# Attention over item lists, fp32: tiles of 64 batches on 2 partitions each, and products on eight 64x32 tiles of the array

## What was changed

A tile holds 64 batches, 2 partitions to a batch and 100 items to a partition, so a run is 25,600 bytes; there are 32 tiles of keys and 32 of values, with two buffers for each kind. Each product is split by rows of the array: 64 rows (32 batches) by 32 columns, two row tiles by four column tiles, with one PSUM bank for each row tile, so a tile has 200 products and the kernel 6,400 where it had 3,200. The query and the placed mask of a tile go into one PSUM bank (`prepare`), the mask with 2 products of 100 columns for a tile where it had 4 of 50. GpSimd multiplies 30 of 100 items where it had 12 of 50. The softmax goes tile by tile. The denominators come from the sums of weights directly, without a spread of them on GpSimd. ScalarE's program takes the exponentials of tile n+1 behind the evacuation of tile n. The first tile of keys comes in two halves; the last tile of keys is loaded ahead of the last three tiles of values, and the one before it ahead of the last four; the last tile of values comes in three pieces of 50, 25 and 25 items.

```diff
-    PARTS = 4
+    PARTS = 2
     TB = P // PARTS
     LI = L // PARTS
 
-    RT, ST, GR = 4, 2, 2
+    RT = 2
     ROUNDS = B // (TB * RT)
-    LEAD = 3
-
-    PI = 12
-
-    COLS = 4
+    TILES = RT * ROUNDS
+
+
+    ROWS, COLS = 2, 4
+    RP = P // ROWS
+    CB = TB // ROWS
+
+    SLOTS = 2
+    SI = LI // SLOTS
+
+    PI = 30
+
+    PIECES = [(0, 50), (50, 75), (75, 100)]
     SQ = 32
     SCALE = float(D) ** -0.5
     MASKED = 100000000.0
 
-    assert COLS * TB == P and RT * TB == P and RT * LI <= 512 and ROUNDS * P == B
+    DC = 256
+
+    assert COLS * CB == P and RT * TB == P and ROUNDS * P == B and D + LI <= 512
...
-        spread = sb("spread", [P, RT, LI, TB])
-        sum_spread = sb("sum_spread", [P, RT, TB])
+        query_sb = sb("query_sb", [P, RT, D])
+        dots = sb("dots", [P, RT, LI])
+        scores = sb("scores", [P, RT, LI])
+        peak = sb("peak", [P, RT, SQ])
+        peak_t = sb("peak_t", [P, RT, SQ])
+        batch_peak = sb("batch_peak", [P, RT, SQ // PARTS])
+        shift = sb("shift", [P, RT, SQ])
+        weights = sb("weights", [P, RT, LI])
+        weight_sum = sb("weight_sum", [P, RT])
+        spread = sb("spread", [P, RT * SLOTS, SI, CB])
         recip = sb("recip", [P, 1])
-        crossed = sb("crossed", [P, 2, D])
+        credit = sb("credit", [P, 2])
+        crossed = sb("crossed", [P, RT, ROWS, D])
...
+        prep = [ps("prep0"), ps("prep1")]
+
+        cross = [ps("cross0", ROWS * 512), ps("cross1", ROWS * 512)]
+        mixed_ps, out_ps = ps("mixed_ps"), ps("out_ps")
...
-            def load_keys(r, j, first):
-
-                if not first:
-                    sp.wait_ge(summed, RT * (r - 1) + j + 1)
+            def load_keys(n_r, j, first):
...
+                if not first:
+                    sp.wait_ge(summed, RT * (n_r - 1) + j + 1)
                 sp.dma_start(key_sb[j][:, :, :].rearrange("p i d -> p (i d)"),
-                             keys_v[RT * r + j]).then_inc(keys_in[j], 16)
-
-            def body(r, first, left):
+                             keys_v[RT * n_r + j]).then_inc(keys_in[j], 16)
+
+            def free_values(r, j, first):
+
+                if not first:
+                    sp.wait_ge(cross_ready, RT * (r - 1) + j + 1)
+
+            def load_values(r, j, first):
+                free_values(r, j, first)
+                sp.dma_start(value_sb[j][:, :], values_v[RT * r + j]).then_inc(values_in[j], 16)
+
+            def body(r, first):
                 for j in range(RT):
-                    if j + LEAD < RT:
-                        load_keys(r, j + LEAD, first)
-                    elif left:
-                        load_keys(r + 1, j + LEAD - RT, False)
-
-                    if not first:
-                        sp.wait_ge(cross_ready, RT * (r - 1) + j + 1)
-                    sp.dma_start(value_sb[j][:, :], values_v[RT * r + j]).then_inc(values_in[j], 16)
-
-            load_keys(0, 0, True)
+                    load_values(r, j, first)
+                    load_keys(r + 1, j, False)
...
+            half = LI // 2 * D
+            sp.dma_start(key_sb[0][:, 0:LI // 2, :].rearrange("p i d -> p (i d)"),
+                         keys_v[0, :, 0:half]).then_inc(half_key_in, 16)
             sp.dma_start(mask_raw[:, 0, :], mask_v[:, 0, :]).then_inc(mask_in, 16)
-            load_keys(0, 1, True)
+            sp.dma_start(key_sb[0][:, LI // 2:, :].rearrange("p i d -> p (i d)"),
+                         keys_v[0, :, half:]).then_inc(keys_in[0], 16)
             sp.dma_start(target_sb[:, HEAD:, :], target_rest).then_inc(target_rest_in, 16)
             sp.dma_start(wv_sb[:, :], w_value).then_inc(wv_in, 16)
-            load_keys(0, 2, True)
+            load_keys(0, 1, True)
             sp.dma_start(mask_raw[:, 1:, :], mask_v[:, 1:, :]).then_inc(mask_rest_in, 16)
-            rounds(sp, body)
+            body(0, True)
+            with sp.Fori(1, ROUNDS - 2) as r:
+                body(r, False)
+
+            last = ROUNDS - 1
+            for j in range(RT):
+                load_keys(last, j, False)
+                load_values(last - 1, j, False)
+            load_values(last, 0, False)
+            free_values(last, 1, False)
+            for n, (i0, i1) in enumerate(PIECES):
+                sp.dma_start(value_sb[1][:, i0 * D:i1 * D],
+                             values_v[TILES - 1, :, i0 * D:i1 * D]).then_inc(pieces_in[n], 16)
...
             def spread_weights(r, j, first):
-                k, h = j // ST, j % ST
                 pool.wait_ge(exps_ready, RT * r + j + 1)
                 if not first:
                     pool.wait_ge(cross_ready, RT * (r - 1) + j + 1)
-                nc.gpsimd.tensor_tensor(
-                    spread[:, j, :, :], weights[:, k, h, :].unsqueeze(2).to_broadcast([P, LI, TB]),
-                    own[:, :].unsqueeze(1).to_broadcast([P, LI, TB]), ALU.mult).then_inc(spread_ready, 1)
-                if h == ST - 1:
-                    if not first:
-                        pool.wait_ge(denom_ready, r)
+                for s in range(SLOTS):
                     nc.gpsimd.tensor_tensor(
-                        sum_spread[:, ST * k:ST * (k + 1), :],
-                        weight_sum[:, k, :].unsqueeze(2).to_broadcast([P, ST, TB]),
-                        own[:, :].unsqueeze(1).to_broadcast([P, ST, TB]),
-                        ALU.mult).then_inc(sums_spread, 1)
+                        spread[:, SLOTS * j + s, :, :],
+                        weights[:, j, s * SI:(s + 1) * SI].unsqueeze(2).to_broadcast([P, SI, CB]),
+                        own[:, :].unsqueeze(1).to_broadcast([P, SI, CB]), ALU.mult).then_inc(spread_ready, 1)
 
             def body(r, first, left):
 
-                multiply(r, 2)
+                multiply(r, 1)
                 spread_weights(r, 0, first)
-                multiply(r, 3)
-                spread_weights(r, 1, first)
                 if left:
                     multiply(r + 1, 0)
...
             dve.wait_ge(peak_clear, 1)
+            dve.wait_ge(half_key_in, 16)
...
+            def tile(r, j, first):
+                n = RT * r + j
+                dve.wait_ge(keys_in[j], 16 * (r + 1))
+
+                dve.wait_ge(query_copied, n + 1)
+                nc.vector.tensor_tensor(key_sb[j][:, PI:, :], key_sb[j][:, PI:, :],
+                                        prep[j][:, 0:D].unsqueeze(1).to_broadcast([P, LI - PI, D]),
+                                        ALU.mult).then_inc(multiplied, 1)
+                dve.wait_ge(multiplied, n + 1)
+                dve.wait_ge(first_multiplied, n + 1)
+                nc.vector.tensor_reduce(out=dots[:, j, :], in_=key_sb[j][:, :, :],
+                                        axis=AX.X, op=ALU.add).then_inc(summed, 1)
+                dve.wait_ge(summed, n + 1)
+
+                if not first:
+                    dve.wait_ge(exps_ready, RT * (r - 1) + j + 1)
+                nc.vector.scalar_tensor_tensor(
+                    out=scores[:, j, :], in0=dots[:, j, :], scalar=SCALE,
+                    in1=prep[j][:, D:D + LI], op0=ALU.mult, op1=ALU.add).then_inc(masked, 1)
+                dve.wait_ge(masked, n + 1)
+                nc.vector.tensor_reduce(out=peak[:, j, 0:1], in_=scores[:, j, :],
+                                        axis=AX.X, op=ALU.max).then_inc(peaked, 1)
+                dve.wait_ge(peaked, n + 1)
+                nc.vector.transpose(peak_t[:, j, :], peak[:, j, :]).then_inc(turned, 1)
+                dve.wait_ge(turned, n + 1)
+                nc.vector.tensor_reduce(out=batch_peak[:, j, :],
+                                        in_=peak_t[:, j, :].rearrange("p (m o) -> p m o", o=PARTS),
+                                        axis=AX.X, op=ALU.max, negate=True).then_inc(grouped, 1)
+                dve.wait_ge(grouped, n + 1)
+                nc.vector.transpose(shift[:, j, :],
+                                    batch_peak[:, j, :].unsqueeze(2).to_broadcast([P, SQ // PARTS, PARTS])
+                                    ).then_inc(shift_ready, 1)
+
+            def body(r, first):
+                tile(r, 0, first)
+                if not first:
+                    invert(r - 1)
+                tile(r, 1, first)
+
+            body(0, True)
+            with dve.Fori(1, ROUNDS) as r:
+                body(r, False)
...
+            def evacuate(r, j, first):
+                act.wait_ge(cross_ready, RT * r + j + 1)
+                if not first:
+                    act.wait_ge(picked, RT * (r - 1) + j + 1)
+                nc.scalar.copy(crossed[:, j, :, :],
+                               cross[j][:, :].rearrange("p (g x) -> p g x", g=ROWS)[:, :, 0:D]
+                               ).then_inc(cross_copied, 1)
...
-            def make_query(r, k, first):
-                pe.wait_ge(target_spread, GR * r + k + 1)
-                if not first:
-                    pe.wait_ge(multiplied, RT * (r - 1) + ST * (k + 1))
-                for t in range(ST):
```

(212 more changed lines are left out.)

200 lines of the change are left out of this document (53 added, 147 removed).

## What the kernel has to compute

```python
B, L, D = (512, 200, 64)     # the inputs themselves have B = 2048
scaler = jnp.float32(D) ** 0.5
q = target_key @ W_target.T
k = jnp.einsum('bld,ed->ble', item_keys, W_item)
v = jnp.einsum('bld,ed->ble', item_values, W_value)
scores = jnp.einsum('bd,bld->bl', q, k) / scaler
scores = scores + -100000000.0 * (1.0 - mask.astype(scores.dtype))
w = jax.nn.softmax(scores, axis=1)
return jnp.einsum('bl,bld->bd', w, v)
```

## The kernel as it stood

| | before |
|---|---|
| median of 3 runs | 515.51 us (515.44 to 515.68) |
| the profiled execution, time | 515.65 us |
| the profiled execution, span | 513.9 us |
| TensorE matmul busy | 359.1 us (70%) |
| VectorE busy | 432.5 us (84%) |
| GpSimd busy | 311.2 us (61%) |
| ScalarE busy | 72.7 us (14%) |
| HBM read | 211.93 MB, 413 GB/s over the span |
| keys, 64 transfers | 1600 KB each, 24.3 us from issue to landing |
| values, 64 transfers | 1600 KB each, 27.3 us from issue to landing |

### Profiler output for the unedited kernel

How to read it: one execution, slowest core, us unless ns; L and a number is a source line. 1 busy time by engine, 2 the same in 40 slices (tenths; PEclk the granted TensorE clock), 3 DMA queues, 4 the chain that set the end, 5 groups by cost and what they waited for, 6 DMA issues and landing times.

```text
span 513.9 us, 16839 instructions
## 1 busy us (share of the span) xinstructions
PE 359.1 (70%) x7251; PEld 334.3 (65%) x7251; DVE 432.5 (84%) x309; ACT 72.7 (14%) x311; POOL 311.2 (61%) x168
## 2 busy tenths in 40 slices
PE   1937659496776949679496776939668494756845
PEld 0837548495766939668495766939668494756834
DVE  0899999988988988888988888988888988888860
ACT  2221111111011110111111011110111111011011
POOL 3476665756665665665656665665665656665652
PEclk9996576756566575665757566575665758576678
DMA  8999999999999999999999999999999999999991
GB/s 327 392 428 427 425 417 423 431 423 426 429 425 424 431 429 423 426 430 424 425 429 430 423 427 430 420 429 429 427 422 431 428 422 428 430 427 420 428 423 67
DMA packets 23361, 212.71 MB, mean 414 GB/s; under 512 B 4656, under 2 KB 6832, under 8 KB 6960
## 3 DMA queue, kind: packets, MB, share of 16 engines
q1 hardware_dynamic: 20736, 211.77, 97.8%
q10 hardware_dynamic: 2608, 0.69, 0.6%
HBM read 211.93 MB, written 0.52 MB: 413 GB/s over the span
## 4 chain that ended last, share of the span: by engine, by line
DMA 69%; PE 16%; issue 6%; DVE 4%; POOL 2%; ACT 1%; POOLq 1%; SPq 0%; ACTq 0%; DVEq 0%
DMA value<-in_r_item_values 68%; PE cross L447 11%; PE mask_ps L413 3%; POOL spread L185 2%; DVE dots L248 2%; DVE key L243 2%; DMA wi_sb<-in_L_rec_W_item 1%; POOLq L44 1%; PE query L393 0%; PE mixed_ps L456 0%; PE out_ps L468 0%; PE denom_ps L463 0%; ACT target_t L293 0%; PE cross L402 0%; SPq L146 0%
## 5 line engine op out<-in xcount | busy, mean ns | idle before, releaser
L447 PE MATMUL cross<-value,spread 128*32 128x64 f32 x6400 | 183.2, 305 | 129.8 <-issue 68.8
L447 PEld LDWEIGHTS cross<-value,spread 128*32 128x32 f32 x6400 | 168.8, 168 | 135.1 <-issue 133.8
L248 DVE TENSOR_REDUCE dots<-key 128x50 f32<-128x3200 f32 x64 | 223.1, 3486 | 2.2
L243 DVE TENSOR_TENSOR key<-key,query 128x2432 f32<-128x2432 f32 x64 | 171.8, 2685 | 53.9 <-DMA key<-in_r_item_keys 40.3
L185 POOL TENSOR_TENSOR spread<-weights,own 128x1600 f32<-128x1600 f32 x64 | 184.4, 2881 | 47.1 <-ACT weights L337 47.1
L175 POOL TENSOR_TENSOR key<-key,query_sb 128x768 f32<-128x768 f32 x64 | 116.3, 1819 | 145.5 <-DMA key<-in_r_item_keys 136.6
L413 PE MATMUL mask_ps<-mask_f,place 128*128 128x50 f32 x512 | 110.2, 410 | 3.7 <-issue 2.3
L413 PEld LDWEIGHTS mask_ps<-mask_f,place 128*128 128x128 f32 x512 | 107.5, 323 | 6.5 <-issue 6.4
L363 ACT COPY crossed<-cross 128x64 f32<-128x64 f32 x64 | 13.5, 212 | 282.9 <-PE cross L447 282.9
L393 PE MATMUL query<-w_query,target_rep 64*128 64x64 f32 x128 | 28.7, 363 | 4.5 <-ACT target_rep L298 3.0
L393 PEld LDWEIGHTS query<-w_query,target_rep 64*128 64x128 f32 x128 | 23.7, 260 | 9.9 <-issue 5.3
(11 more groups left out here) (32 smaller groups left out, 75.0 us busy)
## 6 DMA issues: line engine op xcount, KB each, us to landing
key<-in_r_item_keys SPq DMA_DIRECT2D x64, 1600.0 KB, 24.3
value<-in_r_item_values SPq DMA_DIRECT2D x64, 1600.0 KB, 27.3
mask_raw<-in_r_mask SPq DMA_DIRECT2D x1, 1500.0 KB, 18.0
out<-out_sb ACTq DMA_DIRECT2D x16, 32.0 KB, 8.0
target_sb<-in_r_target_key SPq DMA_DIRECT2D x1, 384.0 KB, 11.6
target_sb<-in_r_target_key ACTq DMA_DIRECT2D x1, 128.0 KB, 7.9
mask_raw<-in_r_mask SPq DMA_DIRECT2D x1, 100.0 KB, 7.9
wt_sb<-in_L_rec_W_target ACTq DMA_DIRECT2D x1, 16.0 KB, 6.9
```

The costliest lines, as they stand in the source:

```text
L243: nc.vector.tensor_tensor(key_sb[j][:, PI:, :], key_sb[j][:, PI:, :], q.unsqueeze(1).to_broadcast([P, LI - PI, D]), ALU.mult).then_inc(mul ...
L248: nc.vector.tensor_reduce(out=dots[:, k, h * LI:(h + 1) * LI], in_=key_sb[j][:, :, :], axis=AX.X, op=ALU.add).then_inc(summed, 1)
L447: last = nc.tensor.matmul(cross[j % 2][q:q + TB, 0:D], spread[:, j, i, :], value_sb[j][:, i * D:(i + 1) * D], start=(i < COLS), stop=(i >= ...
```

## On the chip

Change in run time: +7.8%.

| | before | after |
|---|---|---|
| median | 515.51 us (5 runs) | 566.15 us (5 runs, 554.42 to 574.07) |
| ratio | | 1.0783 (95% interval 1.0755 to 1.0811) |
| span of the profiled execution | 513.9 us | 572.1 us |
| VectorE busy | 432.5 us | 410.1 us |
| GpSimd busy | 311.2 us | 320.2 us |

The change made the kernel slower, by 7.8% in the recorded ratio and by 9.8% from median to median.

A forecast was written before the change was run, and what follows sets the result against it. The prediction took transfers to bound the kernel, with the same bytes moving after the change and the start held equal. It summed 515.5 - 2 (rate) - 2.4 (end) = 511.1 us, likely range 507.5 to 516.

The forecast's parts named there:

- 400 records plus about 4.1 us: TensorE's loop per tile: products, evacuation, exponentials and half a spread take 12 us, hidden under 15.3 us of transfers.
- The rival, 548 us: TensorE mid-kernel: 29.9 ns holds for new records, a tile takes 16.1 us, end near 548 us; slower overall had 0.13.
- The forecast of 20 ns: TensorE's products mid-kernel: records follow at some 20 ns with eight tiles, the 29.9 ns being set by four column tiles.
- The rate, 2 us less: Transfers throughout: runs twice as long halve large transfers' packets, giving 428.5 to 429 GB/s, some 0.4% of about 490 us.
- The end, 2.4 us less: After the data ends: early keys leave landing delay, 100 to 150 records and closing chain, about 8.5 us instead of 10.9.
- The 4.4 us of the forecast: Whole kernel: the gain forecast from rate (2 us) and end (2.4 us) together, with the start held equal.

## Afterwards

### Why the prediction was wrong: the code of the loop was left out of it

The prediction was 511.1 us (507.5 to 516), with 0.82 for faster; measured were 566.15 us against 515.51 in the median, with a recorded ratio of 1.0783.

**The main cause.** The change doubles TensorE's products, 3,200 to 6,400, each four instructions, and with them its loop body, from about 930 to about 1,660 instructions. That body doesn't stay in the engine any more: the instruction queue made 64 transfers of 16.4 KB instead of 14, and TensorE stood still, mostly for 3.5 to 5 us, at every 128 record pairs (256 instructions) in the rounds that loaded. In the trace such a round took 45 us and had 7 transfers on that queue; the next 30 us, with three tiles whose products ran through, had none. Three pairs of kernels show it, each alike but for the length of code. With half of the products left out and the change's buffers, schedule and tiles kept (below, the half-products kernel), the loop had no pause behind its first turn, 10 transfers, and the kernel took 518.5 us; the same work with two rounds in the loop's body made 68 transfers and took 527.9 us. The kernel before with two rounds in its body made 66 transfers and took 526.1 instead of 515.7 us. The complete change with two rounds in its body made 116 transfers, paused in every round and took 715.0 us instead of 566.15. What was not tried is the complete change in a short body; that its own loss comes from the code rests on the half-products kernel, whose products take as long per tile (5.56 us) as the full ones without pauses (5.0 to 5.9). TensorE's clock is not the cause: a full tile's products took 5.0 us at a grant of 0.73 and 5.9 us at 0.51, a difference of 0.9 us, and a round of two tiles that loaded took 14 us more than the transfers' 30.5.

**What a load of code costs depends on two things.** One is how many a round needs: at 3.5 to 3.6 in 30.5 us nearly all hide beside the transfers (9.4 and 10.4 us lost in the whole kernel), while at 6.5, with 11 us of products and twice the 4 us from products to the next products, a round of the changed kernel took 45 us (267 to 312). The other is the traffic: in the last four tiles a pause was 3.8 us beside transfers at 421 GB/s, 2.4 to 2.9 us at 240 GB/s and 1.3 to 1.4 us in the last 12 us, where they moved 5 GB/s. That a load of code waits for its turn behind the transfers is an inference from these three; no run varied the traffic alone. The Trainium skill, "Runtime: NRT & Kernel Launch", section "Instruction fetch mechanics", says that TensorE's instruction memory is refilled in blocks of 256 instructions and that crossing a block is mostly hidden. The trace agrees with the size (a pause at every 127 or 128 pairs, 16.4 KB each) and not with the hiding.

**The step that failed: "400 records plus about 4.1 us", 12 us, hidden.** The prediction gave TensorE for a tile 400 records at some 20 ns and 4.1 us of evacuation, exponentials and spread, 12 us in all, hidden beside 15.3 us of transfers. As a sum of execution it was right, even cautious. Where code was at hand, 400 records took 5.0 to 5.9 us (12.5 to 14.8 ns apart) and a tile followed the last after 9.9 us. But the sum put fetching instructions at nothing, without a reason, and in a round that loaded it cost 6.5 pauses of up to 5 us. The kernel before offered hints of it: its page has an instruction queue with 14 transfers, 0.23 MB, none of them between 100 and 460 us, and at 68 and at 501 us, near such transfers, the 100 records of a tile are cut by gaps of 3.4 and 1.2 us put down to "issue". The 68.8 us of "issue" before its products are not the hint: most of it is one gap of 3.7 to 4.0 us ahead of a tile in nearly every round of the loop, where that queue moved nothing.

**The rival, 548 us because eight tiles would keep the pitch of 29.9 ns, was near the time for a wrong reason.** The change's full tiles had 12.5 to 14.8 ns from record to record. The forecast of 20 ns rested on a wrong reading too. It took the 29.9 ns of mid-kernel as set by the four column tiles, because a late group had 18.5 (its grant was 0.86). Both are on four column tiles, and they differ in the granted clock. The first two stretches are the kernel before, the third is the change (us; matmuls and weight loads of the products, evacuation; clock, DMA share, GB/s):

```profile
208.70:211.80 3.10, 2.99 (x100) 2.75 (x100) 0.00 (x0) 0.50 0.99 413
454.90:456.70 1.80, 1.65 (x100) 1.49 (x100) 0.02 (x1) 1.00 0.96 400
...
478.80:484.80 6.00, 5.93 (x400) 5.72 (x400) 0.00 (x0) 0.51 1.00 430
```

On four tiles the pitch was 29.9 ns at a grant of 0.50 (the 1.2 GHz level) and 16.5 ns at 1.00 (2.4 GHz); on eight it was 14.8 ns at 0.51. So at the lower level the tiles do work side by side. That the forecast of 20 ns lay on the safe side was luck. The Trainium skill, "TensorEngine Tiling (Array Packing)", section "Key Properties", says that tiles operate independently; the trace agrees, with twice the rate.

**The rate, 2 us less: right, and somewhat low.** Without pauses the half-products kernel moved 431 GB/s through whole rounds where the kernel before moved 427 in rounds of the same length. That is 0.9%, some 4 us of 450, where 0.4% was forecast. That the longer runs are its cause is not shown, as the two kernels differ in more; and in the complete change the pauses cost far more, a mean of 373 GB/s over the span against 414.

**The end, 2.4 us less: wrong in sign.** The prediction took it that loading the last keys early leaves only the last 25 items' products behind the data, and didn't follow the value buffers. With two of them, the last values wait for the products of the tile two before, and the last three tiles of values now come without keys between them. With half of the products, all 208 records of the last tile still ran after 505.4 us, when the transfers had all but ended. Putting the last two tiles of keys back behind a tile of values each, with half of the products too, gave 514.3 for 518.5 us, 4.2 us faster. In the complete change the last four tiles took 60 us, with 12 transfers of code, for in the unrolled rounds every block of code is new.

**Whether the changed tiles can win at all:** with half of the products left out, so that the loop's code is not loaded again, and with the order at the end put back, 514.3 us is 0.3% under the kernel before (0.9970, 0.9959 to 0.9981). The 4.4 us of the forecast were too many even there.

### What to carry to other kernels

Count the instructions of an engine's loop body when a change splits its work into more and smaller pieces, and read the instruction queue's line and the "issue" gaps inside a tile's products before forecasting: bodies of 890 and 930 instructions stayed in TensorE here, those of 1,660 to 3,320 were loaded again. In this kernel, with its queues full of large transfers, each 256 instructions that were loaded again cost mostly 3.5 to 5 us of standing still; ask whether a round has room for that. Read a pitch together with the granted clock of its stretch before a reason is given for it. When loads are put in another order, follow the buffers too: what is asked for last may have to wait for what is computed last.

### What the runs showed of the hardware that was not expected

- A loop body of about 1,660 instructions was loaded again in some rounds and ran free in others: of 14 rounds in the loop five beside the first showed pauses through both tiles, in one and the same execution. What decides it wasn't tried. It goes with the spread of the single runs, 554 to 574 us, where the 715 us kernel, which pauses in every round, had 714.55 and 715.52.
- A block of code was not had for nothing even beside idle queues: at 5 GB/s each 256 instructions cost 1.3 to 1.4 us of standing still. Mid-kernel, some pauses were shorter where TensorE had just waited some 10 us for values: 1.2 us at 269 us and 2.5 us at 366 us, where most were over 4. What decides that wasn't tried.
- The recorded clock of the half-products kernel can't be taken at its word. It stands at 1.0 all through, but the four records that place a tile's mask took 1.17 us in every tile, as in the changed kernel's stretches at 0.50 (142 us), and not 0.69 us as in its stretches at 1.00 (152 us). The changed kernel too is recorded at 1.00 at its start, where they took 1.17 us. So TensorE most likely ran at the lower level through the whole half-products kernel, and that this kernel lost so little isn't owed to a faster clock. The two runs of the 715 us kernel are recorded with means of 1.0 and 0.533 and took 714.55 and 715.52 us. What sets the 26.7 ns pitch of the half-products kernel, on four tiles of 64x32, wasn't tried.
